# First chunk of a macaron MoE–attention–MoE layer: tokens by tile, gate and up weights in two column pieces, vector work reordered

**Profile.** The page is one execution under the profiler, slowest core; times in us unless marked ns, Lnnn a source line. Parts: engine busy times, 40 slices in busy tenths (PEclk is TensorE's granted clock), DMA queues, the critical chain, the costliest instruction groups (busy, mean ns, idle before and its releaser), DMA issues. The chain is left out here.

```text
span 664.5 us, 11478 instructions
## 1 busy us (share of the span) xinstructions
PE 651.0 (98%) x4062; PEld 561.5 (85%) x4062; DVE 455.1 (68%) x1296; ACT 242.4 (36%) x519; POOL 122.1 (18%) x195
## 2 busy tenths in 40 slices
PE   8999999999999998999999999999999999999998
PEld 3787888879788897998998998887888978889788
DVE  5976676767747467876867867857686666856553
ACT  4333232332324334444444444444232342323321
POOL 2113040322102403331321312101011010110100
PEclk9999999999999999999999999999999999999999
DMA  7570002000000000000000000000000000000001
GB/s 243 159 227 1 1 17 77 0 0 0 0 0 1 1 1 1 2 1 1 0 2 1 2 1 1 1 1 0 33 2 32 0 32 32 0 32 0 33 0 65
DMA packets 16456, 16.67 MB, mean 25 GB/s; under 512 B 1696, under 2 KB 15904, under 8 KB 16416
## 3 DMA queue, kind: packets, MB, share of 16 engines
q1 hardware_dynamic: 14640, 13.78, 6.5%
q10 hardware_dynamic: 1776, 2.38, 1.0%
HBM read 11.96 MB, written 4.19 MB: 24 GB/s over the span
## 5 line engine op out<-in xcount | busy, mean ns | idle before, releaser
L260 PE MATMUL s<-xt_hi,gu_hi 128*128 128x512 f32 x384 | 124.1, 404 | 1.2 <-ACT xt_hi L154 0.8
L260 PE MATMUL s<-xt_lo,gu_hi 128*128 128x512 f32 x384 | 120.9, 396 | 0.3 <-DVE xt_lo L193 0.3
L260 PE MATMUL s<-xt_hi,gu_lo 128*128 128x512 f32 x384 | 120.7, 395 | 0.4 <-DVE gu_lo L526 0.4
L532 DVE TENSOR_TENSOR moe_gu<-moe_sg,s 128x512 f32<-128x512 f32 x96 | 65.6, 684 | 79.2 <-PE s L260 47.2
L446 ACT ACTIVATE moe_h_hi<-moe_hid 128x512 fp32r<-128x512 f32 x96 | 60.7, 632 | 159.0 <-DVE moe_hid L538 158.2
L660 PE MATMUL q<-dn_hi,moe_h_hi 128*128 128x256 f32 x384 | 110.0, 287 | 1.2 <-DVE moe_h_lo L543 1.2
L660 PE MATMUL q<-dn_hi,moe_h_lo 128*128 128x256 f32 x384 | 107.9, 281 | 0.0
L660 PE MATMUL q<-dn_lo,moe_h_hi 128*128 128x256 f32 x384 | 107.7, 280 | 0.0
L260 PEld LDWEIGHTS s<-xt_hi,gu_lo 128*128 128x128 f32 x384 | 71.9, 187 | 18.4 <-DVE gu_lo L526 0.8
L260 PEld LDWEIGHTS s<-xt_lo,gu_hi 128*128 128x128 f32 x384 | 72.0, 188 | 18.1 <-DVE xt_lo L193 0.8
L260 PEld LDWEIGHTS s<-xt_hi,gu_hi 128*128 128x128 f32 x384 | 68.1, 188 | 16.7 <-issue 1.0
(11 more groups left out here) (196 smaller groups left out, 1103.7 us busy)
## 6 DMA issues: line engine op xcount, KB each, us to landing
x<-in_x SPq DMA_DIRECT2D x8, 512.0 KB, 3.5
out<-x SPq DMA_DIRECT2D x7, 512.0 KB, 2.9
moe_raw_gu<-in_wq SPq DMA_DIRECT2D x3, 512.0 KB, 8.1
moe_raw_gu<-in_proj SPq DMA_DIRECT2D x3, 512.0 KB, 4.9
moe_raw_gu<-in_w_gate ACTq DMA_DIRECT2D x2, 384.0 KB, 4.9
moe_raw_gu<-in_w_up ACTq DMA_DIRECT2D x2, 384.0 KB, 6.0
wq_proj<-in_w_down ACTq DMA_DIRECT2D x1, 768.0 KB, 8.8
wk<-in_wk SPq DMA_DIRECT2D x1, 512.0 KB, 4.0
```

The source lines that it names most:

```text
L260: last = self.nc.tensor.matmul(out, self.w[a][:, k, block_of], b[:, par, k, :], start=i == 0, stop=i == len(terms) - 1)
L532: nc.vector.tensor_tensor(gu[:, fb % 2, :], sg[:, fb % 2, :], up_ps[fb % 2], ALU.mult).then_inc(gu_done, 1)
```

**Starting point.**

| what | value |
|---|---|
| time, median of 3 runs | 666.66 us (666.38 to 666.95) |
| time of the profiled execution | 666.26 us |
| its span in the profile | 664.5 us |
| granted TensorE clock, mean | 1.0 |
| TensorE busy | 651.0 us, 98% of the span |
| VectorE busy | 455.1 us, 68% |
| ScalarE busy | 242.4 us, 36% |
| GpSimd busy | 122.1 us, 18% |

**Reference program.**

```python
def moe(x, w_router, w_gate, w_up, w_down):          # 8 experts, 96 hidden features each
    scores = einsum('bsd,ed->bse', x, w_router)
    top, idx = top_k(scores, 2)
    weights = sum(softmax(top)[..., None] * one_hot(idx, 8), axis=-2)
    hidden = silu(einsum('bsd,efd->bsef', x, w_gate)) * einsum('bsd,efd->bsef', x, w_up)
    return einsum('bsef,edf,bse->bsd', hidden, w_down, weights)

def attention(x, WQ, bQ, WK, bK, WV, bV, proj):      # causal, 16 heads of 128, K and V tiled from 4
    Q, K, V = x @ WQ.T + bQ, tiled(x @ WK.T + bK), tiled(x @ WV.T + bV)
    attn = softmax(causal_mask(Q @ K.T)) / sqrt(128)
    return attn @ V @ proj

x = x + 0.5 * moe(layernorm(x), ...)
x = x + attention(layernorm(x), ...)
x = x + 0.5 * moe(layernorm(x), ...)
```

**Modification.** The first chunk's tokens come in four transfers, each with its own semaphore, and are normalised and transposed tile by tile, with the reciprocal root taken for two tiles at a time. Gate and up weights come as a piece of 128 columns (the first feature block) and a piece of the other 640, over both halves of the input features; the transfers are spread anew over the two issuing queues. The matmuls on ones go from 22 to 11. VectorE's work on the first chunk is written out in a new order, and the statistics and the normalising of chunk 2 go from the first chunk into the second. In the attention phase two VectorE operations of `v_value` become one. VectorE's loop over the chunks of the first MoE phase is written out.

```diff
@@ -179,9 +181,51 @@
             last = nc.vector.bn_aggr(buf["mv"][:, k, :], buf["stats"][:, k, :])
         last.then_inc(self.stats_done, 1)
 
+    def statistics_by_tile(self, dve):
+
+        vector, buf = self.nc.vector, self.buf
+        for k in range(CT):
+            dve.wait_ge(self.tile_in[k], 16)
+            vector.bn_stats(buf["stats"][:, k, :], self.x[:, k, :]).then_inc(self.statstep, 1)
+            if k % 2:
+                dve.wait_ge(self.statstep, k)
+                vector.bn_aggr(buf["mv"][:, k - 1, :], buf["stats"][:, k - 1, :])
+                dve.wait_ge(self.statstep, k + 1)
+                vector.bn_aggr(buf["mv"][:, k, :], buf["stats"][:, k, :]).then_inc(self.stats_done, 1)
+
+    def rstd_of_pair(self, pool, h):
+
+        nc, buf = self.nc, self.buf
+        two = slice(2 * h, 2 * h + 2)
+        pool.wait_ge(self.stats_done, h + 1)
+        nc.gpsimd.tensor_tensor(buf["veps"][:, two], buf["mv"][:, two, 1], self.consts["eps"][:, two],
+                                ALU.add).then_inc(self.pstep, 1)
+        pool.wait_ge(self.pstep, h + 1)
+        nc.gpsimd.tensor_tensor(buf["rstd"][:, two], buf["veps"][:, two], self.consts["mhalf"][:, two],
+                                ALU.pow).then_inc(self.rstd_done, 1)
+
+    def normalise_by_tile(self, dve):
+
+        buf = self.buf
+        for k in range(CT):
+            if k % 2 == 0:
+                dve.wait_ge(self.rstd_done, k // 2 + 1)
+            self.nc.vector.tensor_scalar(buf["xn"][:, k, :], self.x[:, k, :], buf["mv"][:, k, 0:1],
+                                         buf["rstd"][:, k:k + 1], ALU.subtract, ALU.mult).then_inc(self.xn_done, 1)
+
+    def transposes_by_tile(self, pe, banks):
+
+        for t in range(CT):
+            pe.wait_ge(self.xn_done, t + 1)
+            for k, bank in enumerate(banks):
+                last = self.nc.tensor.transpose(bank[:, t * P:(t + 1) * P], self.buf["xn"][:, t, k * P:(k + 1) * P],
+                                                self.consts["ident"][:, :])
+                if t == CT - 1:
+                    last.then_inc(self.xt_made, 1)
+
     def normalise(self, dve, c):
         buf = self.buf
-        dve.wait_ge(self.rstd_done, c + 1)
+        dve.wait_ge(self.rstd_done, c + 1 + self.pairs)
         need(dve, self.xt_made, KD * c)
         for k in range(CT):
             last = self.nc.vector.tensor_scalar(buf["xn"][:, k, :], self.x[:, c * CT + k, :], buf["mv"][:, k, 0:1],
...
@@ -326,30 +371,32 @@
 
 
             parts = [(rt_in, raw_rt[:, :, :], w["rt"][:, :, 0:E], w["rt"][:, :, E:2 * E])]
-            for arrived, first_column in ((gate_in, 0), (up_in, F)):
-                for k in range(KD):
-                    cols = slice(first_column, first_column + F)
-                    parts.append((arrived[k], raw_gu[:, k, cols], w["gu_hi"][:, k, cols], w["gu_lo"][:, k, cols]))
+            for i, columns in enumerate((slice(0, P), slice(P, F))):
+                for arrived, first_column in ((gate_in[i], 0), (up_in[i], F)):
+                    cols = slice(first_column + columns.start, first_column + columns.stop)
+                    parts.append((arrived, raw_gu[:, :, cols], w["gu_hi"][:, :, cols], w["gu_lo"][:, :, cols]))
             parts.append((dn_in, raw_dn[:, :, :], w["dn_hi"][:, :, :], w["dn_lo"][:, :, :]))
-            GATE_READY, UP_READY = 1 + KD, 1 + 2 * KD
+            GATE0_READY, UP0_READY, GATES_READY, UPS_READY = 2, 3, 4, 5
 
         if load is not None or store is not None:
             @block.sync
             def _(sp):
                 if load is not None:
-                    for c in range(CHUNKS):
+                    for t in range(CT):
+                        sp.dma_start(x[:, t, :], load["x"][:, t, :]).then_inc(tile_in[t], 16)
+                    sp.dma_start(iota[:, :], load["iota"]).then_inc(small_in, 16)
+                    for c in range(1, CHUNKS):
                         sp.dma_start(x[:, c * CT:(c + 1) * CT, :], load["x"][:, c * CT:(c + 1) * CT, :]).then_inc(x_in, 16)
-                        if c == 0:
-                            sp.dma_start(ident[:, :], load["ident"]).then_inc(id_in, 16)
-
-                        sp.wait_ge(x_in, 16 * (c + 1))
+                        if c == 1:
+                            sp.dma_start(raw_dn[:, :, :], load["w_down"]).then_inc(dn_in, 16)
+                        sp.wait_ge(x_in, 16 * c)
                     for n in ("ident_b", "mask_b"):
                         sp.dma_start(consts[n][:, :], load[n]).then_inc(att_in, 16)
                     for n in ("wk", "wv", "bq", "bk", "bv", "wq", "proj"):
                         if n == "wq":
-                            sp.wait_ge(wlow, UP_READY + 1)
+                            sp.wait_ge(wlow, UPS_READY + 1)
                         sp.dma_start(load["attn"][n][0], load["attn"][n][1]).then_inc(att_in, 16)
-                    sp.wait_ge(wlow, UP_READY)
+                    sp.wait_ge(wlow, UPS_READY)
                     for i, n in enumerate(("wq", "proj")):
                         if i:
                             sp.wait_ge(folded, R - 1)
@@ -372,7 +419,8 @@
                 nc.gpsimd.memset(consts["eps"][:, :], EPS).then_inc(prep.consts_set, 1)
                 nc.gpsimd.memset(consts["mhalf"][:, :], -0.5).then_inc(prep.consts_set, 1)
                 pool.wait_ge(prep.consts_set, 2)
-                prep.rstd_of(pool, 0)
+                for h in range(CT // 2):
+                    prep.rstd_of_pair(pool, h)
                 prep.rstd_of(pool, 1)
                 prep.token_weights(pool, 0, None)
             def add_head_group(i, r):
...
@@ -420,13 +471,12 @@
         @block.scalar
         def _(act):
             if load is not None:
+                act.dma_start(ident[:, :], load["ident"]).then_inc(id_in, 16)
+                act.dma_start(raw_gu[:, :, 0:P], load["w_gate"][:, :, 0:P]).then_inc(gate_in[0], 16)
                 act.dma_start(raw_rt[:, :, :], load["w_router"]).then_inc(rt_in, 16)
-                for k in range(KD):
-                    act.dma_start(raw_gu[:, k, 0:F], load["w_gate"][:, k, :]).then_inc(gate_in[k], 16)
-                for k in range(KD):
-                    act.dma_start(raw_gu[:, k, F:2 * F], load["w_up"][:, k, :]).then_inc(up_in[k], 16)
-                act.dma_start(iota[:, :], load["iota"]).then_inc(small_in, 16)
-                act.dma_start(raw_dn[:, :, :], load["w_down"]).then_inc(dn_in, 16)
+                act.dma_start(raw_gu[:, :, F:F + P], load["w_up"][:, :, 0:P]).then_inc(up_in[0], 16)
+                act.dma_start(raw_gu[:, :, P:F], load["w_gate"][:, :, P:F]).then_inc(gate_in[1], 16)
+                act.dma_start(raw_gu[:, :, F + P:2 * F], load["w_up"][:, :, P:F]).then_inc(up_in[1], 16)
 
                 load_table(nc, act, warm, ACT.Silu)
 
@@ -477,19 +527,19 @@
                 hi(c, par, 5)
 
             if load is not None:
-                for n in range(GATE_READY):
+                for n in range(UP0_READY):
                     weight_high(n)
                 prep.xt_high(act, 0, 0, 0, misc_ps)
                 prep.xt_high(act, 0, 0, 1, banks["q"][0][:, :])
-                for n in range(GATE_READY, UP_READY):
-                    weight_high(n)
+                weight_high(UP0_READY)
                 silu(0, 0)
                 prep.logits_out(act, 0, misc_ps)
-                weight_high(UP_READY)
+                weight_high(GATES_READY)
                 prep.pair_weights(act, 0)
                 silu(0, 1)
+                weight_high(UPS_READY)
+                silu(0, 2)
                 prep.xt_high(act, 1, 1, 0, early_ps)
-                silu(0, 2)
                 hi(0, 0, 0)
                 prep.xt_high(act, 1, 1, 1, misc_ps)
                 hi(0, 0, 1)
...
@@ -548,18 +598,20 @@
                 nc.vector.tensor_tensor(x[:, c * CT + k, :], dn_ps[k % 2][:, 0:D], x[:, c * CT + k, :],
                                         ALU.add).then_inc(dn_free, 1)
 
-            def chunk(c, par, first, last):
-                opened = first and load is not None
-                if not opened:
-                    gate_up(c, 0)
+            def chunk(c, par, first, last, late=False):
+                gate_up(c, 0)
                 if not first:
                     low(c - 1, 1 - par, FB - 1)
-                if not first and not last:
+                if late:
+                    prep.statistics(dve, c + 1)
+                elif not first and not last:
                     prep.normalise(dve, c + 1)
-                elif first and not opened:
+                elif first:
                     prep.xt_low(dve, c + 1, 1 - par, 0, misc_ps)
                 weigh(c, 0)
                 gate_up(c, 1)
+                if late:
+                    prep.normalise(dve, c + 1)
                 low(c, par, 0)
                 weigh(c, 1)
                 if first:
@@ -571,14 +623,10 @@
...
                         low(c, par, 1)
```

(128 more changed lines are left out.)

**Estimate beforehand.** After the opening TensorE was taken as all but saturated, so only time given up in the first 42 us counts: 2.4 - 1.0 + 0.4 = 1.8 us gained, giving 664.8 us, range 662.9 to 666.9.

**Effect.** Run time stayed within half a per cent, up by 0.15%.

The changed kernel takes 667.82 us, the median of 20 runs (666.16 to 669.74), against 666.66 us for the kernel before (20 runs, 666.22 to 667.79). The ratio is 1.0015, with a 95% interval of 1.0008 to 1.0021: a small loss, clear of the noise. The profiled execution took 668.25 us, with a span of 666.4 us. TensorE's busy time hardly moved, 650.6 us after 651.0. But that sum holds the matmuls on ones, 7.88 us of it before and 4.47 after; the other 4040 operations, the same number in both, took 643.1 us before and 646.1 after.

A forecast was written before the change was run, and what follows sets the result against it.

The forecast's parts named there:

- where VectorE has slack: First MoE phase: chunk 2's statistics and normalising, 1.40 and 1.38 us, leave VectorE's busy 24 to 34 us for the second chunk.
- The way to the other side: Opening: with 11 matmuls on ones TensorE may stay slow into some 16 real matmuls; with VectorE waits, about 668.2 us.
- the middle class: Whole kernel: a time within 0.2% of the kernel before, chance 0.33.
- The early start: Opening: last normalised tile at about 7.6 us instead of 9.19, first gate product at about 8.8, 2.4 us sooner.
- By tile, the transfers cost about as much: Opening's token loads: four transfers cost about as much, statistics overlap arrivals, only the last pair's root, normalising and transposes stay serial.
- The charge of 1 us for new waits: TensorE, about 1 us: later large weight splits, and the second transposed half split just before the second router product.
- The merged attention operation: Attention phase: merging the operations gives at most a few tenths, 0.4 us in the sum.

**Why the prediction was wrong.**

The forecast was 664.8 us, a gain of 1.8; the kernel took 667.82, a loss of 1.2.

The main cause is two pauses of TensorE that the change brings in, with a half clock behind each: the granted clock fell from 1.00 to 0.50, from 2.4 to 1.2 GHz. The first pause lies between the filler matmuls on ones, cut from 22 to 11, and the first gate product. The second lies in the second chunk, where TensorE waits 1.98 us for normalised tokens because the statistics of chunk 2 had been moved there. With 18 matmuls on ones and those statistics put back, and all else of the change kept, the kernel took 664.68 us, 3.1 us less than with the change as it is and 1.9 us less than before. With the ones alone at 18 it took 666.40 us, with the statistics alone put back 665.60. TensorE's operations other than the matmuls on ones took 643.1 us in the trace before, 646.1 in the changed kernel's and 642.8 with both edits.

**The step that failed:** that the statistics and the normalising of chunk 2 leave VectorE's busy stretch for the second chunk, "where VectorE has slack", at no cost in the sum. VectorE does have slack there, but not before the moment at which the result is needed. The statistics started at 40.56 us, the normalised tiles were ready at 45.17, and TensorE, whose order has the transposes behind the first down product, stood from 43.25. A busy share says how much an engine can take on, not by when; the date was to be read from the consumer, TensorE's transposes at 43.82 us in the trace before, and the chain counted back from there: 1.4 us of normalising, 1.3 of GpSimd's root and 1.8 of statistics, about 4.6 us in all. The wait alone is not the whole price either: in the changed kernel's trace chunk 2's second transposes start 6.30 us after its first (45.23 to 51.53), where the kernel before needed 4.76 (43.82 to 48.58), with a grant of 0.50 from 46.2 to 49.6. From the first down product to those second transposes the change loses 3.6 us. Putting the statistics back is worth 2.2 us in the median, but only 0.6 between runs in which the clock never fell (665.31 with 18 matmuls on ones, 664.68 with the statistics put back as well). So the move at a full clock is a small loss, and the half clock behind the wait makes it a large one.

**The way to the other side that was named, and kept out of the sum:** that 11 matmuls on ones, with pauses between the transposes, would leave the opening's products at the slow pace, for 668.2 us. The trace shows such a stretch: a grant of 0.50 from the ninth microsecond to about 15.5, and 6.53 us from the first gate product to the router's scores, against 4.44 with 18 ones. But it is not the early slow pace carried over, as the prediction had it. The first four transposes, at 6.96 us, took 0.67 us, just as long as with 18 ones, under a grant of 1.00; only the next four, at 8.20, took 0.93 in place of 0.76. So the clock had risen, and fell again behind the pause. The cut of the matmuls on ones stood in the diff, and the chance of 0.07 for a loss beyond 0.2% gave this way little weight; the measured loss, 0.15%, lies in the middle class, which had 0.33. That the time, 667.82, comes near this way's 668.2 is partly luck, since the larger of the VectorE waits is one that the prediction did not see.

**The early start, 2.4 us, came out at 1.5.** "By tile, the transfers cost about as much" did not hold: the whole chunk had landed by 4.49 us, the fourth tile alone is there at 5.88, with pauses of 0.30, 0.58 and 0.25 us on VectorE before the second, third and fourth. The last normalised tile came at 8.48 us instead of the 7.6 that had been put, and from there to the first gate product it took 1.2 us, as forecast. The first tile won time, 3.24 us, and the last, which the first gate product needs, lost it. Whether that comes from cutting the transfer or from the weights' transfers, rearranged beside it, was not run apart. In the three other traces with the new opening the first gate product starts at 9.55, 9.61 and 10.81 us.

**The charge of 1 us for new waits was near the wait that it named, and wrong as a net cost:** TensorE waits 1.35 us for the second low half of the transposed tokens before the second router product. But other waits went, two of 0.42 us among them, and from the router's scores to the first down product the changed kernel is 0.48 us faster. The charge left out the larger wait, at chunk 2.

**The merged attention operation was mis-sized:** put at 0.4 us in the sum, it gave 0.94 us by itself, 665.67 against 666.61.

With both pauses taken out the kernel gains 1.9 us, close to the forecast 1.8. That too is partly luck: the early start was put 0.9 us too large, and a charge for waits that was too large and an attention gain that was too small make up for it.

The Trainium skill, in "TensorE: Matmul & The Clock Gate", section "HAM oscillation — how this bites in real kernels", says that a matmul stream that idles while it waits for data is throttled again and resumes cold, so that a wait costs more than its length. The trace agrees: 1.98 us of waiting, and then 1.54 us more between chunk 2's two transposes; the waits in the Trainium skill's example are longer than this one. The same page of the Trainium skill, in Part 1, says that the gate's timing does not start with the kernel, so that the cold opening differs from run to run. The runs are in line with it: the slow pace of the matmuls on ones ends at about 4.7 us in the trace with 18 of them and at about 7.3 in the trace before, the changed kernel's mean grants go from 0.992 to 1.0 and its times over 3.6 us, and with 18 ones a wait of 1.94 us was once followed by a grant of 1.00.

What stays open: why the clock fell behind the wait of 1.98 us and not behind that of 1.94. A mean grant of 1.0 does not prove an undisturbed opening, since the matmuls on ones are slow at first, some 406 ns each on the mean (11 in 4.47 us), in a stretch for which the profile reports 1.00. The one run of the changed kernel with 1.0 still took 666.67 us, and its trace was not taken.

**What to carry to other kernels.**

When work is moved to an engine's quieter stretch, find the first consumer there and count the chain back from it; slack behind that date is worth nothing. A kernel that TensorE bounds can pay for a new pause twice, once for the wait and once for the half clock that can follow. Here it helped to let the filler matmuls reach as far as the first real work (18 in place of 11 took 1.4 us off), so choose their number by when the data arrive. When a transfer is cut into pieces, ask when the last one lands, if the first real product needs them all.

**What the hardware showed that was not expected.**

An idle time of 1.98 us on a TensorE that had been busy without a pause since 28 us was followed by a grant of 0.50 for some 3.4 us (46.2 to 49.6), and the fall came after the work had resumed (grant 1.00 from 45 to 46 us, 0.60 from 46 to 47). Almost the same wait, 1.94 us in the trace with 18 matmuls on ones, brought no fall.

The pace of the matmuls on ones changes at another moment in each run: 11 took 4.47 us in one and 4.61 in another, 18 took 5.68 and 6.21, 22 took 7.88 and 7.02. So a fixed number of them ends at a different time from run to run, and part of a comparison's spread may come from there; that is not shown.

Four transfers of 128 KB in place of one of 512 KB, with more transfers of the other queue in flight beside them, brought the first tile 1.25 us sooner (3.24 against 4.49) and the last 1.39 us later (5.88). From 4 to 6 us the DMA engines moved 181 and 186 GB/s, where before they had moved 395 and 363. In another trace with the same four transfers the last tile came at 6.80 us.
